# Gated heads of the first layer: exponent, key and query operands widened to 128 rows with exact zeros, keys placed by GpSimd

## The edit

Three operands of the exponent and score products get 128 partitions in place of 4 or 32. `query_exponent` and `sel` hold zeros in partitions 4 to 127. The keys `ks` have a copy of their own for each head, with the head's 32 partitions filled and the others zero, and are multiplied with all 128 channels of the queries. The zeros are written by GpSimd (`query_exponent` in the gates' stage, `sel` and `ks` at the start of the heads' stage, the load of `sel` waits for its zeros), and GpSimd also places and scales the keys, four instructions of 32 x 256 for each sequence in place of one of 128 x 256 on VectorE.

```diff
 
 
 
-    def body(loaded, projected, u_split, exp_ready, own, w_ready, softplus_ready, lf_ready, lf_turned, cs_ready, cs_turned, M_ready, M_turned, m_ready, floor_ready):
+    def body(loaded, projected, u_split, exp_ready, own, w_ready, softplus_ready, lf_ready, lf_turned, cs_ready, cs_turned, M_ready, M_turned, m_ready, floor_ready, cleared):
         with ExitStack() as s:
             sb = sbuf(nc, s)
             gk = sb("gk", [P, 3, 2 * L0_NH])
...
                     last = nc.tensor.transpose(bankM[:, t * L0_NH:(t + 1) * L0_NH], rows_M[:, t * P:(t + 1) * P], C.ident[0:L0_NH, 0:L0_NH])
                 last.then_inc(M_turned, 1)
 
+            @block.gpsimd
+            def _(pool):
+                nc.gpsimd.memset(G.query_exponent[:, :], 0.0).then_inc(cleared, 1)
+
             @block.scalar
             def _(act):
                 nc.scalar.preload_act_table_set(LN_EXP)
...
                 last.then_inc(M_ready, 1)
                 dve.wait_ge(M_ready, 1)
 
-                st.then(nc.vector.tensor_scalar(G.query_exponent[:, :], rows_M[:, :], LOG2E, MAGIC, ALU.mult, ALU.add))
-                st.then(nc.vector.tensor_scalar(G.query_exponent[:, :], G.query_exponent[:, :], MAGIC, -EXP1, ALU.subtract, ALU.mult))
+                dve.wait_ge(cleared, 1)
+                st.then(nc.vector.tensor_scalar(G.query_exponent[0:L0_NH, :], rows_M[:, :], LOG2E, MAGIC, ALU.mult, ALU.add))
+                st.then(nc.vector.tensor_scalar(G.query_exponent[0:L0_NH, :], G.query_exponent[0:L0_NH, :], MAGIC, -EXP1, ALU.subtract, ALU.mult))
                 dve.wait_ge(M_turned, 1)
                 st.then(nc.vector.tensor_copy(z[:, :, :].rearrange("p t h -> p (t h)"), bankM[:, 0:NT * L0_NH]))
                 split_exponent(nc, st, flat(z), n3[:, :], r3[:, :])
...
                 eighth_power(nc, st, G.key_factor[:, :])
                 eighth_power(nc, st, G.query_factor[:, :])
     run_stage(nc, ["loaded", "projected", "u_split", "exp_ready", "own", "w_ready", "softplus_ready", "lf_ready", "lf_turned", "cs_ready", "cs_turned", "M_ready", "M_turned", "m_ready",
-                   "floor_ready"], body)
+                   "floor_ready", "cleared"], body)
 
 
 def mlstm_heads(nc, C, G):
 
     NH, HD = L0_NH, L0_HD
 
-    def body(loaded, staged, d_ready, s_ready, d_made, c_ready, pv_ready, sq_ready, logs, y_ready, root_ready, o_ready, o_turned, added, own):
+    def body(loaded, staged, d_ready, s_ready, d_made, c_ready, pv_ready, sq_ready, logs, y_ready, root_ready, o_ready, o_turned, added, own, cleared, keys_ready):
         with ExitStack() as s:
             sb = sbuf(nc, s)
             maskb = sb("maskb", [P, P], BF16)
-            sel = sb("sel", [NH, NH, P])
+            sel = sb("sel", [P, NH, P])
             rms = sb("rms", [P, 1])
-            ks = sb("ks", [P, 2, S])
+            ks = sb("ks", [P, 2, NH, S])
             VA = sb("VA", [P, 2, 2, NH, HD + 1])
             dm = sb("dm", [P, NH, 384], I32)
             cT = sb("cT", [P, NH, 384])
...
             @block.sync
             def _(sp):
                 sp.dma_start(maskb[:, :], C.c["causal_kq"]).then_inc(loaded, 16)
-                sp.dma_start(sel[:, :, :], C.c["head_rows"]).then_inc(loaded, 16)
+                sp.wait_ge(cleared, 1)
+                sp.dma_start(sel[0:NH, :, :], C.c["head_rows"]).then_inc(loaded, 16)
                 for h in range(NH):
                     sp.dma_start(rms[h * HD:(h + 1) * HD, :], C.i["L0_xattn_rms_scale"].unsqueeze(1)).then_inc(loaded, 16)
 
...
                     if i >= NH * B:
                         return
                     n, h = i // NH, i % NH
-                    g = slice(32 * h, 32 * h + 32)
-                    exponent, q = G.query_exponent[:, tokens(n)], C.HT[g, tokens(n)]
+                    exponent, q = G.query_exponent[:, tokens(n)], C.HT[:, tokens(n)]
                     if i >= 2:
                         pe.wait_ge(d_made, i - 1)
                     D = bankD[i % 2]
...
                         pe.wait_ge(c_ready, i - 1)
                     if h == 0:
                         pe.wait_ge(staged, n + 1)
+                        pe.wait_ge(keys_ready, NH * (n + 1))
                     Z = bankS[i % 2]
-                    nc.tensor.matmul(Z[:, 0:S], ks[g, n % 2, 0:P], q, start=True, stop=True, skip_group_check=True)
-                    nc.tensor.matmul(Z[:, S:S + P], ks[g, n % 2, P:S], q[:, P:S], start=True, stop=True, skip_group_check=True).then_inc(s_ready, 1)
+                    nc.tensor.matmul(Z[:, 0:S], ks[:, n % 2, h, 0:P], q, start=True, stop=True, skip_group_check=True)
+                    nc.tensor.matmul(Z[:, S:S + P], ks[:, n % 2, h, P:S], q[:, P:S], start=True, stop=True, skip_group_check=True).then_inc(s_ready, 1)
 
                 def values(i):
                     n, h, p = i // NH, i % NH, i // NH % 2
...
                         scores(NH * n + h + 2)
                     turn(n - 1)
                 turn(B - 1)
+
+            @block.gpsimd
+            def _(pool):
+                nc.gpsimd.memset(sel[:, :, :], 0.0).then_inc(cleared, 1)
+                nc.gpsimd.memset(ks[:, :, :, :], 0.0).then_inc(cleared, 1)
+                pool.wait_ge(cleared, 2)
+                for n in range(B):
+                    if n >= 2:
+                        pool.wait_ge(s_ready, NH * (n - 1))
+                    for h in range(NH):
+                        g = slice(32 * h, 32 * h + 32)
+                        nc.gpsimd.tensor_scalar(ks[g, n % 2, h, :], C.CT[g, tokens(n)], float(HD) ** -0.5, None, ALU.mult).then_inc(keys_ready, 1)
 
             @block.scalar
             def _(act):
...
                         dve.wait_ge(s_ready, NH * (n - 1))
                     kf = G.key_factor[:, eight(n)]
                     nc.vector.tensor_copy(VA[:, p, :, :, HD].rearrange("p t h -> p (t h)"), kf)
-                    nc.vector.tensor_tensor(VA[:, p, :, :, 0:HD].rearrange("p t h d -> p (t h) d"), C.CN[:, 2 * n:2 * n + 2, :].rearrange("p t (h d) -> p (t h) d", h=NH), kf.unsqueeze(2).to_broadcast([P, 8, HD]), ALU.mult)
-                    nc.vector.tensor_scalar(ks[:, p, :], C.CT[:, tokens(n)], float(HD) ** -0.5, None, ALU.mult).then_inc(staged, 1)
+                    nc.vector.tensor_tensor(VA[:, p, :, :, 0:HD].rearrange("p t h d -> p (t h) d"), C.CN[:, 2 * n:2 * n + 2, :].rearrange("p t (h d) -> p (t h) d", h=NH), kf.unsqueeze(2).to_broadcast([P, 8, HD]), ALU.mult).then_inc(staged, 1)
 
                 def head(i):
                     n, h = i // NH, i % NH
...
                 normalise(B - 1)
                 root(B - 1)
                 residual(B - 1)
-    run_stage(nc, ["loaded", "staged", "d_ready", "s_ready", "d_made", "c_ready", "pv_ready", "sq_ready", "logs", "y_ready", "root_ready", "o_ready", "o_turned", "added", "own"], body)
+    run_stage(nc, ["loaded", "staged", "d_ready", "s_ready", "d_made", "c_ready", "pv_ready", "sq_ready", "logs", "y_ready", "root_ready", "o_ready", "o_turned", "added", "own", "cleared", "keys_ready"], body)
 
 
 def l0_xattn(nc, C):
...
     G = Core()
     with ExitStack() as s:
         sb = sbuf(nc, s)
-        G.query_exponent = sb("query_exponent", [L0_NH, TOK])
+        G.query_exponent = sb("query_exponent", [P, TOK])
         G.em_col, G.key_factor, G.query_factor, G.key_exponent = (sb(n, [P, NT * L0_NH]) for n in ("em_col", "key_factor", "query_factor", "key_exponent"))
         mlstm_gates(nc, C, G)
         mlstm_heads(nc, C, G)
```

## The computation

```python
def _L0_xattn_ref(q, k, v, igate_kernel, igate_bias, fgate_kernel, fgate_bias, rms_scale):
    def _mlstm_head(q, k, v, ig, fg, eps=1e-06):
        s, dh = q.shape
        log_f = jax.nn.log_sigmoid(fg)
        cs = jnp.concatenate([jnp.zeros((1, 1), log_f.dtype), jnp.cumsum(log_f, axis=0)], axis=0)
        neg = jnp.asarray(-0.7 * jnp.finfo(cs.dtype).max, cs.dtype)
        log_d = jnp.where(jnp.tri(s, dtype=bool), (cs - cs.T)[1:, 1:] + ig.T, neg)
        m = jnp.max(log_d, axis=-1, keepdims=True)
        d = jnp.exp(log_d - m)
        c = q @ (k.T / jnp.sqrt(dh)) * d
        n = jnp.maximum(jnp.sum(c, axis=-1, keepdims=True), jnp.exp(-m))
        return c / (n + eps) @ v
    gate_in = jnp.concatenate((q, k, v), axis=-1)
    ig = (gate_in @ igate_kernel + igate_bias).swapaxes(-1, -2)[..., None]
    fg = (gate_in @ fgate_kernel + fgate_bias).swapaxes(-1, -2)[..., None]
    ...
    h = jax.vmap(jax.vmap(_mlstm_head))(qh, kh, vh, ig, fg)
    var = jnp.mean(jnp.square(h.astype(jnp.float32)), axis=-1, keepdims=True)
    h = (h * jax.lax.rsqrt(var + 1e-06)).astype(h.dtype) * (1.0 + rms_scale)
    return h.swapaxes(1, 2).reshape(b, s, e)
...
x = x + _L0_xattn_ref(_layernorm(x, axis=-1), ctx_1024, ctx_1024, ...)
```

## Where the time went without the edit

| | |
|---|---|
| time, median of 3 runs | 4367.65 us (4354.64 to 4371.32) |
| time of the profiled execution | 4369.99 us |
| its span | 4368.2 us |
| TensorE busy | 3584.1 us, 82% |
| VectorE busy | 2786.5 us, 64% |
| ScalarE busy | 2200.4 us, 50% |
| GpSimd busy | 1334.1 us, 31% |
| mean granted clock of TensorE | 0.862 |

### Its profile

How to read it: one execution, slowest core, us unless ns; L and a number is a source line. 1 busy time by engine, 2 the same in 40 slices (tenths; PEclk the granted TensorE clock), 3 DMA queues, 4 the chain that set the end, 5 groups by cost and what they waited for, 6 DMA issues and landing times. The chain is left out here.

```text
span 4368.2 us, 70531 instructions
## 1 busy us (share of the span) xinstructions
PE 3584.1 (82%) x23314; PEld 2258.8 (52%) x23314; DVE 2786.5 (64%) x8764; ACT 2200.4 (50%) x5112; POOL 1334.1 (31%) x1009
## 2 busy tenths in 40 slices
PE   4953882477999799989988998899899976975888
PEld 3731331233677377647764775577467732433455
DVE  4455658554887488658856884787488745545523
ACT  1012231133787488658865884788478722322421
POOL 0001000100665166436624661666166400000000
PEclk6555796677999899989999999999899977986889
DMA  0002400231000100000000000000000004103000
GB/s 21 0 6 57 45 15 0 44 47 32 5 4 5 28 4 5 3 28 5 4 23 9 4 5 22 9 5 5 27 4 5 4 6 70 20 7 74 17 29 10
DMA packets 132936, 77.76 MB, mean 18 GB/s; under 512 B 56010, under 2 KB 124632, under 8 KB 132572
## 3 DMA queue, kind: packets, MB, share of 16 engines
q1 hardware_dynamic: 132572, 73.21, 8.5%
HBM read 52.35 MB, written 13.64 MB: 15 GB/s over the span
## 5 line engine op out<-in xcount | busy, mean ns | idle before, releaser
L1750 PE MATMUL psum<-Wqkv,xs 128*128 128x512 f32 x1152 | 634.8, 640 | 88.9 <-DVE xs L1865 55.0
L1973 POOL TENSOR_TENSOR t<-qk,TB 128x512 f32<-128x512 f32 x384 | 569.2, 1504 | 58.3 <-ACT sqk L2000 58.3
L1923 DVE CUSTOM_DVE_ANT_0 sml<-psum,win,nrq 128x160 f32<-128x160 f32 (+1 forms) x1536 | 471.2, 362 | 179.7 <-PE psum L1774 177.1
L2052 ACT ACTIVATE el<-sml,nml 128x160 f32<-128x160 f32 (+1 forms) x1536 | 510.1, 409 | 47.2 <-DVE nml L1923 45.6
L1978 POOL TENSOR_TENSOR t<-t,t 128x1024 f32<-128x1024 f32 x192 | 458.1, 2386 | 15.1
L1178 ACT ACTIVATE PT<-psum 128x1024 f32<-128x1024 f32 (+1 forms) x256 | 245.6, 969 | 407.4 <-PE psum L1021 223.4
L1796 PEld LDWEIGHTS psum<-VV,pO 128*128 128x128 f32 x3072 | 379.2, 192 | 57.2 <-issue 37.3
L1981 POOL TENSOR_TENSOR t<-t,rt 128x512 f32<-128x512 f32 x192 | 205.7, 1071 | 659.7 <-DVE rt L1888 659.2
L1796 PE MATMUL psum<-VV,pO 128*128 128x65 f32 x3072 | 389.1, 270 | 6.6 <-ACT pO L2067 6.1
L984 PE MATMUL psum<-KS,QS 48*128 48x256 bf16 (+2 forms) x1024 | 196.1, 308 | 186.3 <-DMA KS<-qk_parts 90.2
L1774 PE MATMUL psum<-kTl,qTl 64*128 64x160 f32 (+1 forms) x3072 | 293.7, 310 | 0.0
(11 more groups left out here) (485 smaller groups left out, 6688.3 us busy)
## 6 DMA issues: line engine op xcount, KB each, us to landing
qk_parts<-parts SPq DMA_DIRECT2D x24, 512.0 KB, 2.6
QS<-qk_parts SPq DMA_DIRECT2D x384, 32.0 KB
KS<-qk_parts SPq DMA_DIRECT2D x384, 32.0 KB
Wqkv<-in_L_ffn_Wqkv_dram SPq DMA_DIRECT2D x18, 512.0 KB, 5.2
VP<-VV SPq DMA_DIRECT2D x192, 32.5 KB, 1.9
Wo<-in_L_ffn_Wo_dram SPq DMA_DIRECT2D x6, 512.0 KB, 6.1
mi<-in_mask_Bx1xSxS_ik_dram SPq DMA_DIRECT2D x1, 2048.0 KB, 8.7
WV<-in_L_ffn_expert_wv_dram SPq DMA_DIRECT2D x4, 512.0 KB
```

The lines of the kernel that those rows point to most:

```text
L1750: nc.tensor.matmul(F[:, :], xs[:, u // 2 % 2, u % 2 * P:(u % 2 + 1) * P], Wqkv[:, w:w + CH], start=True, stop=True).then_inc(p_full, 1)
L1923: last = nc.vector.tensor_tensor_reduce(sm[:, c % 2, k, 0:W], SC[c % 2][:, hh, x * W:(x + 1) * W], win[:, u % 2, 0, KW - W:KW], nrq8[:, u ...
L1973: nc.gpsimd.tensor_tensor(t2[:, :, H, d * H2:(d + 1) * H2], qk[:, :, H, (1 - d) * H2:(2 - d) * H2], TB[:, u % 2, :, d * H2:(d + 1) * H2].u ...
L2052: last = nc.scalar.activation(e[:, c % 2, k, KW - W:KW], sm[:, c % 2, k, 0:W], ACT.Exp, scale=-1.0, bias=nm[:, c % 2, k:k + 1])
```

## Expected

TensorE was taken to bound the heads' stage: 96 us work, 12 us stalls and 2 us start make 110 in place of 152 us. With a few us from the next layer norm, the gain is about 44 us: 4324 us, range 4302 to 4366.

## Timing with the edit

The edit saved 1.4% of the run time.

| | before | after |
|---|---|---|
| time, median | 4361.15 us (4353.2 to 4371.32, 4 runs) | 4296.14 us (4292.01 to 4307.23, 4 runs) |
| ratio, 95% interval | | 0.9856 (0.9833 to 0.9879) |
| span of the profiled execution | 4368.2 us | 4305.3 us |
| mean granted clock | 0.862 | 0.878 |
| first to last exponent product | 107.6 to 260.1 us | 108.1 to 205.1 us |

The change makes the kernel faster by 65 us. The two traces differ by 62.9 us in span, and 56.1 us of that are there when the heads' stage ends (272.0 less 215.9). The other 7 us come up in stages that the change doesn't touch: the lead is 57 us where the next stage's products begin (438.1 less 381.0), 63 us at 1086.2 less 1023.1, and neither trace gives a reason. They are no more than single executions differ by, for those of the kernel before alone spread over 18 us. The interval of the ratio is 53 to 73 us.

What follows compares the result with a forecast made beforehand.

Steps and rivals of the forecast that it cites:

- The direction: Whole kernel: faster by over 0.5%, chance 0.80; within 0.5%, chance 0.17; slower, chance 0.03.
- the main step: Heads' stage: with all rows filled with data or zeros, TensorE's clock rises from 0.50 to 1.00 soon after the start.
- One ground for it: Later stages: those that keep TensorE as busy with tall operands were said to run at clock 1.00.
- TensorE's term of 96 us: Heads' stage: TensorE's 152 us become about 96 us at clock 1.00, with no matmul taken away or added.
- 12 of stalls: Heads' stage: 12 us added because normalising and staging sit between heads while only two banks buffer.
- 2 of a later start: Start of the heads' stage: clearing before the first keys and the load waiting for it add about 2 us.
- The ratio of 0.63: TensorE's 128x128 f32 transpose: 446 ns at clock 0.50 and 280 ns at 1.00, used to scale the heads' stage.
- below 3: GpSimd in the heads' stage: four key instructions take below 3 us for each sequence of 13 us, off the path.
- The strongest way to the other side: Heads' stage: clock stays at 0.50 because added rows are zeros or faster TensorE idles; time about 4370 us.
- That idle time would hold the clock down: Heads' stage: TensorE idles once faster, so the clock doesn't rise; 17.11 of 20 us busy with 128 rows had 0.50.

## Afterwards

### Why the prediction missed its range

**What made the kernel faster.** TensorE set the pace of the heads' stage, and the change shortens its work in two ways. It spares TensorE pauses around the places where operands of 4 or 32 rows alternated with operands of 128, 0.73 us for an undisturbed head at the same clock; and it lifts the granted clock from 0.50 (1.2 GHz) to 1.00 (2.4 GHz) for most of the stage. With the pauses alone gone (only 72 to 128 of the changed kernel's 128 rows read in the exponent and key products, clock still 0.50) the stage took 134.5 us in place of 152.5 and the kernel 4326.13 us against 4350.12, ratio 0.9948. With all 128 rows read the clock rose, the stage took 97.0 us, and the kernel 4296.14 us against 4361.15, ratio 0.9856. So of the 55.5 us saved between the first and the last exponent product about 18 are pauses and 37.5 the clock. The pauses aren't what holds the clock down: with a product of 32 rows and one column put ahead of the exponents and ahead of the keys, which brings them back, the clock still rose to 1.00 and the kernel took 4324.86 us against 4349.66.

**The direction and the main step were right.** I had said that VectorE and GpSimd are not the limit, that the clock would rise because all rows are filled, even with zeros, and that it would do so soon after the start. It rose some 5 us into the stage. With only the height of the operands put back and everything else kept, the clock was 0.50 and the ratio 1.0014 (0.9993 to 1.0035).

**One ground for it was misread.** I had taken the window from 580 to 600 us, TensorE busy 18.90 of 20 us at 1.00, for a later stage with tall operands. It isn't one: 64 of its 212 matmuls have 48 or 51 rows, in bf16. Two lines of the kernel before, from the stages that this window belongs to:

```profile
L984 PE MATMUL psum<-KS,QS x1024: 226/279/418, 438.1 to 4109.6; 48*128 48x256 bf16 x88, 49*128 49x256 bf16 x43, 48*128 48x128 bf16 x40
L1013 PE MATMUL psum<-QS,KS x1024: 213/271/418, 458.0 to 4124.7; 51*128 51x256 bf16 x124, 52*128 52x256 bf16 x43, 51*128 51x128 bf16 x4
```

And from 40 to 60 us all products have 128 rows, of 8 columns each, at 0.50. So the number of rows decided the clock in this stage, in f32 products of 128 and 256 columns, and is no rule for every stage; that the forecast of a rise came true owes something to luck.

**The step that failed: TensorE's term of 96 us, with the clock as the only effect.** The sum was 96 us of work, 12 of stalls and 2 of a later start. Without its waits of 13.2 us for VectorE's `cT`, TensorE took about 84 of the 97.0 us. The term erred in three ways, of which the first two made it too long and the third too short. First, I took the matmul work as unchanged, for the number of products and their columns is the same. But a product's duration isn't its cost in the queue. In the kernel before, 0.56 us passed from the second exponent product to the mask and 0.24 from the mask to the keys; between operands of equal height it is 0.43 and 0.11. This could be read from the timeline before; "busy 20.00 of 20 us" hides it, because the records overlap such pauses. In all a head took 4.89 us before and 4.16 after at the same clock. The Trainium skill, TensorEngine Tiling (Array Packing), section Key Properties, says "Changing tiling mode (not just tile) drains the TensorE". The traces agree in so far as pauses come with the change of height; that these heights run in different tiling modes, and that the pause is this drain, no run here shows.

**The ratio of 0.63 was too high.** This is the second error. I scaled TensorE's 152 us by the mean record of a 128x128 transpose at either clock, 446 and 280 ns, and got 96 us. Start to start, a head takes 4.16 us at 0.50 and 2.15 us at 1.00, a ratio of 0.52. Against the 4.89 us of before it is 0.44. About 31 heads of 2.15 us are 67 us.

**The clock didn't stay up.** This is the third error, and it goes the other way: I had the clock at 1.00 all through. In the changed kernel it falls back to 0.50 in between. Single microseconds of that stretch (start:end, length, busy us and instructions of PE, PEld, DVE, ACT, POOL, PEclk, DMA share, GB/s):

```profile
147.00:148.00 1.00, 0.26 (x3) 0.07 (x1) 0.90 (x4) 0.00 (x0) 0.00 (x0) 1.00 0.00 0
148.00:149.00 1.00, 0.00 (x0) 0.00 (x0) 0.97 (x4) 0.63 (x3) 0.00 (x0) 1.00 0.00 0
...
150.00:151.00 1.00, 1.00 (x10) 0.94 (x9) 0.97 (x4) 0.00 (x0) 0.00 (x0) 1.00 0.00 0
151.00:152.00 1.00, 1.00 (x6) 0.81 (x4) 0.86 (x6) 0.00 (x0) 0.00 (x0) 0.53 0.00 0
...
160.00:161.00 1.00, 1.00 (x5) 0.91 (x5) 0.00 (x0) 0.00 (x0) 0.00 (x0) 0.50 0.00 0
161.00:162.00 1.00, 1.00 (x9) 1.00 (x8) 0.71 (x3) 0.00 (x0) 0.00 (x0) 0.85 0.00 0
```

TensorE idles for 2.2 us from 147.3, while VectorE normalises; soon after it resumes, the clock is 0.50 and stays so until 161, though TensorE is busy all the time. Such a wait of 2.1 to 2.2 us comes six times up to the last exponent product. After four of them the clock fell within 4 us, after the two that ended at 165.5 and 192.9 us it didn't; what decides between them stays open. Summed over the 97 us, the granted clock stands at 0.50 for some 30 us, which costs about 14 us by my estimate (30 times 1 less 0.52). 67 + 14 + 13.2 us of waits come to 94 us, against 97.0 measured.

**The stalls were sized right, their consequence wasn't.** I added 12 us of stalls and TensorE waited 13.2 us for `cT`. With a part of the normalising left out the waits were 5.7 us and the stage fell by 19.9 us, to 77.1 us, since the clock then stayed up. The start cost 0.4 us (first exponent product at 108.06 in place of 107.65 us) and not 2, and TensorE waited 0.4 us once for GpSimd's keys. These took 3.4 us for each sequence, where I had said below 3, and stayed off the path. In all I had 110 us from TensorE's first product to the end of its work, start included, and the traces show 97. The gain was forecast at 44 us and measured as 65: 14 us of the difference are the heads' stage (42 us forecast, 56.1 us by its last residual in the traces). The other 7 us are those that the traces show in later stages, and they aren't explained. The kernel before, too, took 4361.15 us beside the changed one and 4367.65 us when I forecast; so the measured 4296.14 us lies 28 us below the forecast of 4324 and 6 us below the lower end of the range, 4302. That end allowed a gain of 66 us, so without the 6.5 us by which the kernel before ran faster the gain of 65 would just have been inside. Only one execution of the changed kernel was traced, the slowest of the four (4307.23 us, mean clock 0.878; the others 0.880 to 0.882), and how long the clock stood at 0.50 in the others isn't known.

**The strongest way to the other side** was that zeros wouldn't raise the clock, and the time would be about 4370 us. They do raise it: with the key products tall already and only the exponents' rows of zeros missing, the clock was 0.50 throughout; with these rows read it rose. Even without a rise the price was wrong, for with the pauses gone and the clock at 0.50 the kernel took 4326.13 us, 24 less than the one before beside it. That idle time would hold the clock down was half right: it does so in stretches, as above.

On what the clock follows, the Trainium skill, TensorE: Matmul & The Clock Gate, section What's actually happening, says that "the default state is throttled, and activity releases the throttle", by how busy the array has been. The traces agree in that the changed kernel's stage starts at 0.50 and the clock rises under work, but busy time as the profile counts it doesn't settle it: before the change TensorE was busy 20.00 of 20 us at 0.50 from 120 to 260 us, and with only the exponents or only the keys tall it was so too, from 120 to 240 us.

### What to carry to other kernels

Where TensorE is always busy and the granted clock still stands at 0.50, look at how many rows its operands have: filling them up with zeros costs nothing in the product itself (0.63 us for a pair of 128 columns with 4, 32, 72 or 128 rows, at 0.50) and raised the clock here, but only when all long products had 128 rows. Try it and read the clock; a later stage with bf16 products of 48 and 51 rows ran at 1.00 as it was. Read the cost of a product from start to start of its neighbours, not from its record, and keep short and tall operands apart: 0.73 us a head was hidden in full busy bars. Once the clock is up, a wait of 2 us of TensorE can cost more than itself (13.2 us of waits cut to 5.7 shortened the stage by 19.9), so shortening the longest stall comes next.

### What the hardware showed beyond what I expected

- Rows of exact zeros count for the clock: with the keys tall and the exponents at 4 rows it stayed at 0.50 for all of 140.8 us; with 124 rows of zeros more in both operands of the exponents it was at 1.00 some 5 to 6 us after the start.
- Most rows weren't enough: with 72 rows of the exponents and 72 to 128 of the keys read it stayed at 0.50 for all of 134.5 us, though the rows left out add only zeros.
- Nor was one kind alone: with only the exponents or only the keys tall, the clock was 0.50 in every window, just as with none (ratios 0.9996 and 0.9982).
- Operands of 72 rows next to operands of 128 cost no pause (0.42 and 0.11 us from the exponents to the mask and from there to the keys), operands of 4 and 32 rows do (0.56 and 0.24 us).
- After idling 2.2 us at 1.00, TensorE ran at 0.50 for about 10 us of unbroken work (151 to 161 us); after two other waits of 2.1 us it didn't fall. With waits of at most 0.9 us it ran at 1.00 from 120 to 180 us.
